# Attention on one core: turning a group's row maxima with one transposition and placing them by DMA

**Profiler page.** One profiled execution on the slowest core, in us unless ns is written; L12 is line 12 of the kernel. 1 busy time (PEld: TensorE's weight loads), 2 busy tenths in 40 slices (PEclk: granted clock), 3 DMA queues, 4 the chain that ended last, 5 costly groups with the idle time before them and its releaser, 6 DMA issues.

```text
span 3350.5 us, 62440 instructions
## 1 busy us (share of the span) xinstructions
PE 3123.9 (93%) x24304; PEld 2199.7 (66%) x24304; DVE 2042.0 (61%) x4172; ACT 1707.3 (51%) x3438; POOL 1778.1 (53%) x1064
## 2 busy tenths in 40 slices
PE   5777769999999959999999999999999999999998
PEld 4655548888888846666666666666666666666665
DVE  6787853333333327666666666766666666666662
ACT  3434433333333305666666665666666665666665
POOL 0000002222222206777778688677777777786886
PEclk9888889999999968999999999999999999999999
DMA  5646554111111171124034044043142241240400
GB/s 191 237 188 231 198 233 145 47 48 49 47 48 49 35 111 18 23 36 58 13 47 58 2 58 52 8 58 39 21 58 29 30 58 20 39 58 2 58 8 8
DMA packets 249186, 227.19 MB, mean 68 GB/s; under 512 B 206176, under 2 KB 206176, under 8 KB 238176
## 3 DMA queue, kind: packets, MB, share of 16 engines
q1 hardware_dynamic: 248928, 223.65, 29.9%
HBM read 135.53 MB, written 88.08 MB: 67 GB/s over the span
## 4 chain that ended last, share of the span: by engine, by line
PE 55%; DVE 5%; ACT 2%; issue 1%; DMA 1%; SPq 0%; DVEq 0%
PE mx L995 15%; PE st L1019 15%; PE pv L1033 13%; DVE pmax L1192 4%; PE misc L1056 3%; PE misc L1062 2%; PE misc L1070 1%; PE misc L1006 1%; ACT p L1147 1%; PE misc L1052 1%; PE misc L1045 1%; PE st L1022 1%; PE mx L998 1%; DVE yh L1219 1%; PE misc L1079 1%
## 5 line engine op out<-in xcount | busy, mean ns | idle before, releaser
L1192 DVE TENSOR_REDUCE pmax<-mx 128x1 f32<-128x512 f32 (+3 forms) x2304 | 1355.9, 638 | 678.2 <-PE mx L995 544.2
L1147 ACT ACTIVATE p<-st 128x512 f32<-128x512 f32 (+3 forms) x2304 | 1142.5, 584 | 771.9 <-PE st L1019 609.3
L1253 POOL TENSOR_TENSOR acc<-acc,p 128x1024 f32<-128x1024 f32 x544 | 1293.7, 2378 | 71.7 <-POOL acc L1253 31.0
L995 PE MATMUL mx<-kst,qst 96*128 96x512 f32 (+3 forms) x2304 | 941.5, 413 | 53.2 <-DMA vh<-v_tokens 35.5
L1019 PE MATMUL st<-qst,kst 98*128 98x512 f32 (+3 forms) x2304 | 942.6, 411 | 8.7 <-ACT p L1147 7.0
L1019 PEld LDWEIGHTS st<-qst,kst 98*128 98x128 f32 x2304 | 437.2, 190 | 302.2 <-issue 184.4
L995 PEld LDWEIGHTS mx<-kst,qst 96*128 96x128 f32 x2304 | 442.5, 192 | 211.4 <-DVE pmax L1192 127.0
L1033 PE MATMUL pv<-p,vh 128*32 128x512 f32 x3584 | 439.6, 600 | 0.9 <-ACT p L1147 0.8
L720 PE MATMUL gu<-m_x_hi,wt 128*128 128x512 f32 x1024 | 399.5, 390 | 23.5 <-DMA wt<-w_ternary 23.5
L721 PE MATMUL gu<-m_x_lo,wt 128*128 128x512 f32 x1024 | 399.3, 390 | 0.0
L775 POOL COPY sqa<-sq 128x512 f32<-128x512 f32 x8 | 4.9, 612 | 733.0 <-ACT sq L761 733.0
(11 more groups left out here) (111 smaller groups left out, 3696.9 us busy)
## 6 DMA issues: line engine op xcount, KB each, us to landing
qst<-qk_split SPq DMA_DIRECT2D x96, 256.0 KB, 12.2
kst<-qk_split SPq DMA_DIRECT2D x96, 256.0 KB, 17.5
qk_split<-e_hi SPq DMA_DIRECT2D x64, 256.0 KB, 2.0
qk_split<-e_lo SPq DMA_DIRECT2D x64, 256.0 KB, 2.3
wq<-w_mlp SPq DMA_DIRECT2D x8, 1536.0 KB, 10.0
w_ternary<-wqo SPq DMA_DIRECT2D x8, 1536.0 KB, 6.8
wt<-w_ternary SPq DMA_DIRECT2D x7, 1536.0 KB, 23.8
m_x_hi<-xn_split SPq DMA_DIRECT2D x9, 1024.0 KB, 4.8
```

What stands on the lines that cost most here:

```text
L995: last = pe.matmul(mx[p % BANKS][:, 0:w], qst[b][0:ROWS, q], kst[b][0:ROWS, kc * G:kc * G + w], start=True, stop=kc < g)
L1147: act.activation(pt[n % RING][:, j, w], st[(TPG * n + j) % BANKS][:, w], ACT.Exp, scale=SCALE).then_inc(p_ready, 1)
L1192: dve.reduce_max(pmax[k % 2][:, t, kc:kc + 1], mx[p % BANKS][:, 0:w], axis=AX.X).then_inc(mx_read, 1)
L1253: own.step(pool.tensor_tensor(out, a, b, ALU.add))
```

**Starting point.**

| what | value |
|---|---|
| time, median of 3 runs | 3355.68 us (3355.55 to 3355.82) |
| the profiled execution's own time | 3352.88 us |
| span of that execution | 3350.5 us |
| TensorE matmul busy | 3123.9 us (93%) |
| VectorE busy | 2042.0 us (61%) |
| ScalarE busy | 1707.3 us (51%) |
| GpSimd busy | 1778.1 us (53%) |

**Task.**

```python
scores = jnp.einsum('bhqd,bhkd->bhqk', q, k) / norm
causal = jnp.tril(jnp.ones((S, S), dtype=bool))[None, None]
scores = jnp.where(causal, scores, mask_value)
attn = jax.nn.softmax(scores, axis=-1)
out = jnp.einsum('bhqk,bhkd->bhqd', attn, v)
...
x = x + _L0_attn_ref(xn, L0_attn_w_qkv, L0_attn_b_qkv) + _L0_ffn_ref(xn, L0_ffn_w_gate_up, L0_ffn_w_proj)
```

**Modification.** The four transpositions of a group's maxima, each 128 partitions x 2 columns into 2 rows of 128, become one of 128 x 8 into 8 rows of 128. ScalarE copies these 8 lines into an SBUF tile of their own and then issues one DMA that lays them as two rows of 512 under Q. TensorE waits for this DMA before the group's first scores, and for the copy before it writes misc again. GpSimd writes the maxima part by part, so that the lines come in the order of the rows. The maxima run 16 quads ahead of the scores where they ran 14. The distance of three quads gets a name and keeps its value.

```diff
-    LEAD = 14
+    LEAD = 16
+    ROW_LEAD = 3
...
-        at = min(limit - 1, begins[ended[n]] - 3)
+        at = min(limit - 1, begins[ended[n]] - ROW_LEAD)
...
-        nm = [sb(f"nm{b}", [P, TPG, MROWS], F32R) for b in range(GROUPS)]
+        nm = [sb(f"nm{b}", [P, MROWS, TPG], F32R) for b in range(GROUPS)]
...
+        lines = [sb(f"lines{b}", [MROWS * TPG, P], F32R) for b in range(GROUPS)]
...
                 pe.wait_ge(nm_ready, kk + 1)
-                for t in range(TPG):
-                    last = pe.transpose(misc[0:MROWS, t * P:(t + 1) * P], nm[kk % GROUPS][:, t, :].bitcast(F32),
-                                        K["ident"][:, :])
-                last.then_inc(nmt_ready, 1)
+                pe.transpose(misc[0:MROWS * TPG, 0:P], nm[kk % GROUPS][:, :, :].rearrange("p r t -> p (r t)").bitcast(F32),
+                             K["ident"][:, :]).then_inc(nmt_ready, 1)
...
                 if j == 0 and q == 0:
-                    pe.wait_ge(qrow_ready, group(n) + 1)
+                    kk = group(n)
+                    pe.wait_ge(row_loaded[kk % GROUPS], DMA * (kk // GROUPS + 1))
...
                 if n in rows_at:
-                    pe.wait_ge(qrow_ready, rows_free)
+                    pe.wait_ge(line_ready, rows_free)
...
-            def rows(kk):
-
-                b, g = kk // NG % 2, ORDER[kk % NG]
+            def lines_of(kk):
+
+                b = kk % GROUPS
                 act.wait_ge(nmt_ready, kk + 1)
-                act.activation(qst[b][ROWS:ROWS + MROWS, g * G:(g + 1) * G], misc[0:MROWS, :], ACT.Copy).then_inc(qrow_ready, 1)
+                if kk >= GROUPS:
+                    act.wait_ge(row_loaded[b], DMA * (kk // GROUPS))
+                act.activation(lines[b][:, :], misc[0:MROWS * TPG, 0:P], ACT.Copy).then_inc(line_ready, 1)
+
+            def spread(kk):
+
+                b, h, g = kk % GROUPS, kk // NG, ORDER[kk % NG]
+                act.wait_ge(line_ready, kk + 1)
+                act.dma_start(qst[h % 2][ROWS:ROWS + MROWS, g * G:(g + 1) * G].bitcast(F32),
+                              lines[b][:, :].bitcast(F32)).then_inc(row_loaded[b], DMA)
...
                 if n in rows_at:
-                    rows(rows_at[n])
+                    lines_of(rows_at[n])
+                    spread(rows_at[n])
```

More of the change, by code:

```diff
@@ L935, in attend @@
         gmax_ready = sem("gmax_ready")
-        nm_ready, nmt_ready, qrow_ready = sem("nm_ready"), sem("nmt_ready"), sem("qrow_ready")
+        nm_ready, nmt_ready, line_ready = sem("nm_ready"), sem("nmt_ready"), sem("line_ready")
+        row_loaded = [sem(f"row_loaded{b}") for b in range(GROUPS)]
         st_ready, p_ready = sem("st_ready"), sem("p_ready")
@@ L1090, in _ @@
                     if kk >= 1:
-                        pe.wait_ge(qrow_ready, kk)
+                        pe.wait_ge(line_ready, kk)
                     turn_maxima(kk)
@@ L1166, in _ @@
             for kk in range(ahead_groups):
-                rows(kk)
+                lines_of(kk)
+                spread(kk)
             exps(0, range(TPG))
@@ L1261, in negate @@
                 pool.sem_inc(pool_gate, 1)
-                own.step(pool.tensor_copy(parts[:, :, 0], m[:, :]))
-                pool.tensor_tensor(parts[:, :, 1], m[:, :], parts[:, :, 0].bitcast(F32),
+                own.step(pool.tensor_copy(parts[:, 0, :], m[:, :]))
+                pool.tensor_tensor(parts[:, 1, :], m[:, :], parts[:, 0, :].bitcast(F32),
                                    ALU.subtract).then_inc(nm_ready, 1)
```

**Outcome.** Slower: a run takes 7.3% more time than it did.

The changed kernel took 3599.52 us (median of 4 runs, 3596.36 to 3605.78) against 3355.75 us before: a ratio of 1.0727, 95% interval 1.0709 to 1.0746. It is slower by 244 us.

What follows compares the result with a forecast made beforehand. The prediction took TensorE's instruction stream to bound attention: -25 us for fewer transpositions, +4 us for the longer lead and +6 us for late rows made -15 us, so 3341 us, range 3316 to 3372 us.

Steps and rivals of the forecast that it cites:

- TensorE's stream bounds attention, and three transpositions fewer give back some 25 us: In attention, TensorE's instruction stream sets the time; three transpositions fewer per group remove 42 us at most, 25 us counted.
- the share of 60%: Part of the 42 us from fewer transpositions counted as arriving, since TensorE otherwise reaches some waits earlier and stays longer: 25 us.
- The longer lead costs about 4 us: Before the first scores VectorE sets the pace; two quads more cost 5 us, the last quads return perhaps 1 us.
- ScalarE's work comes out even: ScalarE's copy shrinks from 585 ns to some 300 ns, but it waits for its copy and issues a DMA: taken as even.
- Some rows come late in a head's loads, 6 us in all: While a head's Q, K and V load, 256 KB take 12.2 us, so some row transfers land late: 6 us lost.
- The slack of 4 to 5 us between turning and use: Between transposition and TensorE's wait lie mostly 4 to 5 us of scores and products, so the row transfer mostly fits.
- The strongest way to slower, 0.5 us at every one of 128 groups: Row transfers queue behind head loads and stores or exceed 4 us, stalling TensorE: +64 us, about 3399 us; slower overall given 0.24.

**Why the prediction was wrong.**

The kernel was forecast 15 us faster and came out 244 us slower. The main cause is one wait in each of 14 heads: the DMA that lays the second group's maxima under Q is issued in the middle of the next head's loads and takes 19.4 us instead of the 4.8 us that it has. TensorE waits 14.5 us, 14 times, 203 us in all. With the same copies, issues and transfers, but the rows laid into a tile that nothing reads and TensorE not waiting for them, the kernel took 3341.95 us, 0.9951 of the kernel before.

A line of the kernel before, on V, the last of a head's loads, with the median us from issue to landing:

```profile
vh<-v_tokens SPq DMA_DIRECT2D x16, 512.0 KB, 26.3
```

- **TensorE's stream bounds attention, and three transpositions fewer give back some 25 us, less about 4 us for the longer lead: right, within the noise.** The kernel without the wait is 16 us faster (0.0049 x 3356 us; 10 to 23 us by the interval), where this part of the sum came to 21 us; the share of 60% in it wasn't tested by itself. The transposition has 0.11 to 0.13 us in the chain for the 0.44 us of the four.
- **The longer lead costs about 4 us: not contradicted.** Alone in the kernel before it gave a ratio of 1.0007 (0.9997 to 1.0018), +2 us, not to be told from none.
- **ScalarE's work comes out even: a little off, and harmless.** Copy 256 ns and issue 620 ns make 0.88 us where the old copy had 0.585 us. TensorE's weight loads waited 79.6 us for exponentials instead of 52.6 us, in the kernel that was faster all the same.
- **Some rows come late in a head's loads, 6 us in all: this is the step that failed.** It measured 203 us of waiting. The prediction took the landing times of single transfers (12.2 us for 256 KB) as a sign of a busy queue and then priced the lateness by feeling. The trace of the kernel before gives a bound. A head's loads are twelve transfers of 256 KB and one of 512 KB, V, which lands 26.3 us after its issue. A row issued 9.6 us after the loads began, and asked for 4.8 us later, should have been held against all that lay ahead of it. It landed 29.0 us after the first load. Nor does chance decide whether a row meets the loads: both hang on the progress of the same head, and in all 14 heads the same row was issued 9.6 us after the first load.
- **The slack of 4 to 5 us between turning and use: right.** It was 4.8 us at the row that waited, and at the other 114 rows TensorE didn't wait. With the loads started only behind it, the late row had landed 1.8 to 2.2 us after its issue.
- **The strongest way to slower, 0.5 us at every one of 128 groups: the right cause in the wrong shape.** Meeting the head's loads is what made the rows late, but 14 groups waited 14.5 us each and the others not at all, and the time given for it, 3399 us, was 200 us short.
- **Left out: the clock.** Between the kernel without the wait and the changed one lie (1.0727 - 0.9951) x 3356 us = 260 us, 18.6 us for each of 14 heads. The idle time is 14.5 us of them. The stretch behind each wait can account for the other 4.1 us: 13 us at a granted clock of 0.54 after 14.6 us of idleness, with 12 matmuls of the second scores (tile st) where the next 13 us, at the full clock, have 18. By these counts 13 x (1 - 12/18) = 4.3 us are lost, an estimate.

What holds the row was narrowed down. With the stores of the finished heads left out the kernel took 3596.1 us, with V loaded in whole lines 3598.0 us, and a row transfer still 19.1 and 19.2 us. So neither the store alone nor V's 128-byte pieces alone are the cause; the 3.5 MB of Q, K and V issued ahead of the row are what the three kernels share, and no run left them out. With the loads started only after that row had landed, the kernel took 3401.3 us and the long waits were gone; the next row, now 10.0 us into the loads, took 18.95 us, but its group had nearly enough time. What keeps that kernel 59 us above the one without the wait is in part new stops of TensorE, eight of 2.7 to 6.2 us and 33.8 us in all, which wait for nothing that the profile shows.

How the engines serve the two queues is only half seen. A transfer of a quarter of the row (4 packets for 10) took 15.2 us for 19.4, and the kernel 3529.9 us. The Trainium skill, "DMA: Bandwidth & Descriptors", section "Queues, rings and completion order", says that a DMA engine takes turns between queues, a packet at a time. The turns themselves can't be seen here, as the profile counts every piece of a transfer as a packet (8436 of under 512 B in the 60 us in which V and a finished head, 4096 pieces of 128 bytes each, were moved); that 4 of these still took 15.2 us means that a time in proportion to their number doesn't account for it alone. The same section says that a transfer's semaphore is raised by a write that lands only after all earlier writes of that engine, whatever their queue. Such a write would hold a small transfer behind the loads' writes; no run here separates this from plain queueing.

**What to carry to other kernels.**

A small DMA on the path isn't priced by its size or by its latency in a quiet stretch, but by the largest burst that another queue can have in flight when it is issued. Look in the profile for what is issued in the 30 us before it and when that lands, and hold this against the time from its issue to its use. If both are tied to the same loop, the collision comes back every round; then move the burst, as starting the loads after the row took off 198 of the 244 us that the change had cost, or keep such small moves on an engine.

**What the runs showed of the hardware.**

- A transfer of 4 KB took 19.4 us and one of 1 KB 15.2 us, on a queue of its own, while 3.5 MB of another queue were under way; issued ahead of the loads, a 4 KB one had landed after 1.8 to 2.2 us.
- A DMA's issue took ScalarE's queue 0.62 us, where the load of V took the sync queue 0.42 us (three loads of 256 KB 1.25 us), and with a quarter of the data 0.57 us.
- With the loads moved behind the row, TensorE stopped once in each of eight heads for 2.7 to 6.2 us, between matmuls that wait for nothing in the profile. Each stop ended 3.3 to 3.9 us after a 16 KB packet of the profile's instruction queue had begun, the first for some 32 us. A wait for instructions fits this; it isn't shown.
- After 14.6 us of idleness TensorE ran 13 us at a granted clock of 0.54; after 1.8 us of waiting in the kernel with the loads moved, its scores stepped by 0.43 us for about 4 us.
